# The last unit's down products of layer 1 in two column halves, each with its own bank, add and store

## The diff under test

The last unit's down products are made in two halves of 128 columns, into banks 2 and 3 in place of bank 4. The sum of the first seven units, which bank 4 holds, is added to the residual as soon as it is there. VectorE adds each half for itself, and each half is stored for itself: the first by SyncE, the second by ScalarE. The wait for the store at the end counts both.

```diff
     def pe_down(self, pe, s):
         pe.wait_ge(self.g_taken, s + 1)
-        for j, tile in enumerate(self.tiles(s)):
-            mm = self.nc.tensor.matmul(self.ps_y[:, 0:H], self.g_t[:, s % 2, j * P:(j + 1) * P], self.raw(s)[:, UV1 + j * H:UV1 + (j + 1) * H],
-                                       start=tile == 0, stop=tile == X1 * F1 // P - 1)
-        mm.then_inc(self.y_made, 1)
+        tiles, last = self.tiles(s), s == self.NS - 1
+
+        for ps, first, width in ((self.ps_v, 0, H // 2), (self.ps_g, H // 2, H // 2)) if last else ((self.ps_y, 0, H),):
+            for j, tile in enumerate(tiles):
+                columns = UV1 + j * H + first
+                mm = self.nc.tensor.matmul(ps[:, 0:width], self.g_t[:, s % 2, j * P:(j + 1) * P], self.raw(s)[:, columns:columns + width],
+                                           start=j == 0 if last else tile == 0, stop=j == len(tiles) - 1 if last else s == self.NS - 2 and j == len(tiles) - 1)
+            mm.then_inc(self.y_made, 1)
...
-        sp.dma_start(out, end.y[:]).then_inc(stored, 16)
+        sp.dma_start(out[:, 0:H // 2], end.y[:, 0:H // 2]).then_inc(stored, 16)
...
                 end.act_root(act)
+        act.wait_ge(end.summed, 2)
+        act.dma_start(out[:, H // 2:], end.y[:, H // 2:]).then_inc(stored, 16)
...
         dve.wait_ge(x_kept, 1)
+
+        dve.wait_ge(experts.y_made, experts.NS - 1)
+        chain(dve, nc.vector.tensor_tensor(x_res[:, 1], x_res[:, 1], experts.ps_y[:, 0:H], ALU.add))
         end.dve_sum(dve, x_res[:, 1], x_mix[:])
-        dve.wait_ge(experts.y_made, experts.NS)
         dve.wait_ge(end.added, 1)
-        nc.vector.tensor_tensor(end.y[:], banks[:, 4, 0:H], x_mix[:], ALU.add).then_inc(end.summed, 1)
+        for n, (ps, part) in enumerate(((experts.ps_v, slice(0, H // 2)), (experts.ps_g, slice(H // 2, H)))):
+            dve.wait_ge(experts.y_made, experts.NS + n)
+            nc.vector.tensor_tensor(end.y[:, part], ps[:, 0:H // 2], x_mix[:, part], ALU.add).then_inc(end.summed, 1)
...
-    nc.sync.wait_ge(stored, 16)
+    nc.sync.wait_ge(stored, 32)
```

## What the kernel has to compute

```python
def _moe_forward(x, gate_w, w_gate, w_up, w_down):      # E = 16 experts, d = 256
    ...
    y = jnp.zeros((T, d), x.dtype)
    for e in range(E):
        g = h @ w_gate[e].T
        u = h @ w_up[e].T
        out = jax.nn.silu(g) * u @ w_down[e].T
        y = y + cw[:, e:e + 1].astype(x.dtype) * out
...
xn = _layernorm(x, axis=-1)
x = x + _L1_attn_ref(xn, ...) + _L1_ffn_ref(xn, ...)
```

## Where the time went without the edit

| what | value |
|---|---|
| time, median of 3 runs | 245.26 us |
| the profiled execution's own time | 245.71 us |
| its span, slowest core (core 5) | 243.9 us |
| spans of the 8 cores | 241.9 to 243.9 us |
| granted TensorE clock | 0.996 to 1.000 |
| TensorE busy | 228.5 us (94%) |
| VectorE busy | 136.5 us (56%) |
| ScalarE busy | 126.9 us (52%) |

### Profiler output for the unedited kernel

How to read it: one execution, slowest core, us unless ns; L and a number is a source line. 1 busy time by engine, 2 the same in 40 slices (tenths; PEclk the granted TensorE clock), 3 DMA queues, 4 the chain that set the end, 5 groups by cost and what they waited for, 6 DMA issues and landing times.

```text
span 243.9 us, 5482 instructions; the slowest of 8 cores (241.9 to 243.9 us)
## 1 busy us (share of the span) xinstructions
PE 228.5 (94%) x2074; PEld 160.6 (66%) x2074; DVE 136.5 (56%) x475; ACT 126.9 (52%) x327; POOL 3.4 (1%) x14
## 2 busy tenths in 40 slices
PE   8799979999989998899999799999988999999992
PEld 7677757787665787557665455665775866567672
DVE  2427667685765379695264317144556897921551
ACT  2437977769666678644432142122649768333140
POOL 1000000000000000000000003000000000000000
PEclk9999999999999999999999999999999999999999
DMA  6999999998030512970599999969899550000000
GB/s 180 288 297 310 294 346 334 344 342 294 16 130 0 175 42 80 280 250 0 203 290 318 331 284 326 328 201 302 234 307 327 174 113 3 0 3 0 3 3 30
DMA packets 13799, 47.45 MB, mean 195 GB/s; under 512 B 1336, under 2 KB 6856, under 8 KB 12744
## 3 DMA queue, kind: packets, MB, share of 16 engines
q1 hardware_dynamic: 13480, 46.45, 60.6%
q10 hardware_dynamic: 288, 0.59, 0.8%
HBM read 46.86 MB, written 0.17 MB: 193 GB/s over the span
## 4 chain that ended last, share of the span: by engine, by line
PE 78%; DVE 10%; ACT 5%; issue 3%; DMA 2%; DVEq 0%; ACTq 0%
PE banks L1265 15%; PE banks L1290 6%; PE banks L620 5%; PE banks L611 4%; PE banks L2196 4%; PE banks L2175 3%; PE banks L664 3%; PE banks L2182 3%; PE banks L87 3%; PE banks L632 3%; PE banks L1277 2%; PE banks L642 2%; PE banks L2051 2%; DMA k_x_res<-in_x 2%; PE banks L2060 2%
## 5 line engine op out<-in xcount | busy, mean ns | idle before, releaser
L1265 PE MATMUL banks<-k_raw,l_kv 128*32 128x256 f32 (+1 forms) x640 | 36.8, 381 | 0.0
L678 ACT ACTIVATE k_raw<-k_raw,at_nb 128x256 f32<-128x256 f32 (+1 forms) x64 | 28.4, 446 | 13.3 <-DVE at_nb L701 13.1
L1265 PEld LDWEIGHTS banks<-k_raw,l_kv 128*32 128x32 f32 x640 | 19.6, 110 | 14.5 <-issue 2.5
L1375 DVE TENSOR_TENSOR x_x_g<-l_kv,banks 128x256 f32<-128x256 f32 x20 | 8.4, 420 | 31.3 <-ACT l_kv L1350 31.3
L701 DVE CUSTOM_DVE_ANT_0 k_raw<-banks,k_small 128x256 f32<-128x256 f32 (+1 forms) x64 | 19.0, 353 | 6.2 <-PE banks L634 6.2
L1350 ACT ACTIVATE l_kv<-banks 128x256 f32<-128x256 f32 x20 | 7.7, 386 | 26.5 <-PE banks L1265 26.4
L1290 PE MATMUL banks<-k_raw,x_x_g_t 128*32 128x256 f32 (+1 forms) x320 | 19.1, 379 | 0.0
L711 DVE TENSOR_SCALAR k_raw<-k_raw,at_ri 128x256 f32<-128x256 f32 (+1 forms) x64 | 16.1, 316 | 0.6
L611 PE MATMUL banks<-at_hn_t,k_raw 128*128 128x256 f32 x64 | 15.3, 382 | 0.6 <-DVE at_pt_b L717 0.6
L1290 PEld LDWEIGHTS banks<-k_raw,x_x_g_t 128*32 128x32 f32 x320 | 10.3, 110 | 7.1 <-issue 0.3
L1356 ACT ACTIVATE x_x_g_t<-banks 128x512 f32<-128x512 f32 x10 | 6.0, 597 | 16.0 <-PE banks L1277 16.0
(11 more groups left out here) (367 smaller groups left out, 439.6 us busy)
## 6 DMA issues: line engine op xcount, KB each, us to landing
k_raw<-in_x_w SPq DMA_DIRECT2D x32, 768.0 KB, 13.3
k_raw<-in_x_w SPq DMA_DIRECT2D x6, 1088.0 KB, 12.0
k_raw<-in_wq_tiles SPq DMA_DIRECT2D x4, 512.0 KB, 11.8
k_raw<-in_x_w SPq DMA_DIRECT2D x2, 960.0 KB, 12.9
k_raw<-in_wo_tiles SPq DMA_DIRECT2D x3, 512.0 KB, 12.2
k_raw<-in_in_w SPq DMA_DIRECT2D x1, 1344.0 KB, 9.6
k_raw<-in_in_w SPq DMA_DIRECT2D x1, 1160.0 KB, 12.3
k_raw<-in_delta SPq DMA_DIRECT2D x1, 1024.0 KB, 15.0
```

The lines of the kernel that those rows point to most:

```text
L678: op = self.nc.scalar.activation(p, p, ACT.Exp, scale=-1.0, bias=self.nb[:, u % 2, n:n + 1], accum_out=self.rs[:, u % 2, n:n + 1])
L1265: mm = self.nc.tensor.matmul(self.ps_uv[u % 2][rows, i * 2 * FS0:(i + 1) * 2 * FS0], self.buf["x"][:, c, first:first + Q1], self.moving(tu ...
```

## On the chip

New time over old: 1.0045, so close to no change.

The changed kernel is slower: 246.58 us (median of 18 runs, 245.84 to 249.15) against 245.25 us for the kernel before in as many runs beside it. The ratio is 1.0045, with a 95% interval of 1.003 to 1.0061, which is 1.1 us (0.7 to 1.5). The profiled execution took 246.4 us, its span is 244.6 us on the slowest core (core 0), and the other cores' spans are 242.9 to 244.5 us. The cores were granted 0.993 to 0.999 of TensorE's full clock; before it was 0.996 to 1.000. Every ratio leaves out the few executions in which a lower granted clock or some other disturbance made the time over 1.5% longer (one or two of the 12 or 13 of each kernel in the experiments), while the medians are of all executions, so that a ratio can differ a little from that of the two medians.

What follows compares the result with a forecast made beforehand. The last engine's arrival at the meeting was taken to bound the end: ScalarE after its add wait, store issue and branch path, 0.7 to 1.2 us later, taken as 0.8 us, giving 246.05 us, range 245.2 to 246.7 us.

Steps and rivals of the forecast that it cites:

- the store does not bound the end: End of the kernel: store landed 1.8 us after issue at 240.24 us, span to 243.9 us; VectorE drains last at 242.2 us.
- TensorE loses nearly nothing: Last down products: twelve half matmul records should take about 1.5 to 1.7 us; six 256-column ones took 1.54 us.
- the early add of the bank runs in idle time: Adds before the end: bank 4's early add falls in VectorE's idle time, so VectorE's branch stays near 239.8 us.
- ScalarE's branch moves to 0.7 us behind VectorE's: ScalarE's branch at block end: 239.8 + 0.3 (half add) + 0.4 (issuing its DMA) = 240.5 us.
- The term that was too small: ScalarE's path from branch to meeting: 2.4 to 2.9 us, arriving at 242.9 to 243.4 us instead of VectorE's 242.2.
- The other side that it named: ScalarE's wait before its branch covers the path's 2.4 to 2.9 us; VectorE stays last, 245.2 us; no separate chance given.

## Afterwards

### Why the prediction of a small loss came true, and which term was too small

The main cause is shown. The second half's store was put ahead of ScalarE's branch to the end of the block, and in the changed kernel it takes 2.6 to 3.6 us from that branch until ScalarE's next instruction runs; this time is called its way over the branch below. With the store there, ScalarE branches 0.8 us after VectorE and is the last engine at the meeting, the place at the end of the block where all engines wait for each other, and on which the clearing of the semaphores and the end of the kernel wait. In the kernel before, with nothing changed but that ScalarE issues its one store, the loss was there (246.82 us against 245.51 us, ratio 1.006, 1.0026 to 1.0093). With both half stores issued by SyncE and all else of the change in place it was gone (ratio 0.9978), and so it was with the second half's store left on ScalarE but behind its branch (ratio 1.000).

The prediction, point by point:

- It said that the store does not bound the end, but the engine that arrives last at the meeting, VectorE. That is right: with VectorE's last operations moved behind its branch, into idle time, and the same adds and store, the kernel took 244.06 us against 245.51 us.
- It said that TensorE loses nearly nothing, with 1.5 to 1.7 us for twelve half records. That is right: they took 1.58 us, against 1.54 us for the six whole ones.
- It said that the early add of the bank runs in idle time. It did, for 0.42 us, with 0.88 us idle ahead of it and 1.71 us behind. A wait that it did not name came up: the sum with the mixer's output started 0.31 us after the reciprocal, where it had followed after 0.03 us. Still the last add ended 0.1 us earlier against the matmuls than before, so this cost the end nothing. What caused it was not tried.
- It said that ScalarE's branch moves to 0.7 us behind VectorE's (0.3 us for half an add, 0.4 us for the issue of the store). It was 0.8 us in all 8 cores.
- The term that was too small is the last: for ScalarE's way over the branch it allowed 2.4 to 2.9 us and leaned to the short end, for a loss of 0.8 us. The short end was VectorE's way; ScalarE's own had been 2.6 to 2.9 us in the kernel before, 2.7 us in the mean of 8 cores, and with that the loss would be 0.8 + 2.7 - 2.5 = 1.0 us. In the changed kernel the way took 2.6 to 3.6 us, 3.1 us in the mean, and this lengthening was in no term. By the traces the meeting came 2.58 us after VectorE's branch before and comes 3.99 us after it now, 1.41 us more. Measured was 1.3 us by the medians (246.58 us, where 246.05 us was forecast) and 1.1 us (0.7 to 1.5) by the ratio.
- The other side that it named, that ScalarE covers its way over the branch in the wait ahead of it, did not come: ScalarE waited from 238.3 us (its square root) to 239.9 us and still took 2.6 us behind its branch, in the slowest core. The wait covers the way only if it stands behind the branch. With it there, the branch came at 238.0 us in that kernel's slowest core, and the store could go out at 241.0 us.

The length of the way over the branch is in the traces, the reason for it is not shown. ScalarE's branch has itself a record of 57 ns. The Trainium skill's page "Advanced Engine Details and Errata", section "Control Flow Timing", gives about 51 ns for an unconditional branch, which L101 is in the code. ScalarE's record is near that and VectorE's is 69 ns long, but TensorE's is 1.4 to 1.9 us in the kernel before; and ScalarE's record is 2% of what the branch costs here. The Trainium skill's page "Runtime: NRT & Kernel Launch", section "Instruction fetch mechanics", says that a taken branch whose target is outside the instruction memory's window forces a fetch by DMA before execution can go on. The trace fits with that: between ScalarE's branch at 240.3 us and its drain at 242.9 us, the queue of instructions moved two packets in core 0 of the changed kernel. Whose they were, the trace does not say. The columns are queue, kind, packets, MB and share of the engines:

```profile
q1 hardware_dynamic: 144, 0.07, 8.5%
q10 hardware_dynamic: 144, 0.07, 8.2%
q14 instruction: 2, 0.02, 2.3%
```

The way is this long although the code hints each branch ahead of time (`mark_branch_hint_location`, a BRANCH_PREFETCH_HINT in the trace). This is ScalarE's hint in core 0 of the changed kernel, 5.4 us ahead of its branch.

```profile
L2484 ACTq BRANCH_PREFETCH_HINT  x1: 55/55/55, 234.9 to 234.9; - x1
```

In the kernel before, the hint stood 3.1 us ahead of the branch. This distance does not order the ways: with 5.5 us in the kernel before with its store on ScalarE the mean way was 2.7 us, and with 3.1 us in the changed kernel with both stores on SyncE it was 2.9 us. No run leaves the hints out, so what they save is not known.

Not settled is why the same way differs between kernels. In the mean of 8 cores VectorE's took 2.5 to 2.6 us with the code of the kernel before and 1.9 to 2.1 us with that of the changed one, and ScalarE's 2.7 us and 2.9 to 3.1 us; TensorE's took 1.4 to 2.0 us and 0.5 to 0.7 us in single cores. So it goes with the code, in both directions, and not with who issues the store. VectorE's shorter way accounts for 0.4 us of the 0.5 us by which the changed kernel with both stores on SyncE lay below the kernel before. No run here isolates what in the code does it.

### What to carry to other kernels

At the end of a kernel, read when each engine reaches the last meeting, not when the result is stored: in the slowest core of the changed kernel the store had landed 1.5 us before the engines met, and an end of the adds 0.1 us earlier could not pay for a later arrival of 1.4 us. Look at both, though: once ScalarE's store stood behind its branch, its landing set the end in three of the 8 cores, by 0.1 to 0.3 us. Before an engine gets a late duty, look at what it has to do afterwards; SyncE had no branch behind its store, ScalarE had one of about 3 us. A jump that an engine must take anyway belongs ahead of its last wait, in idle time: for VectorE that alone gained 1.5 us in the kernel before (ratio 0.994, 0.9919 to 0.9962).

### What the hardware showed beside that

Splitting three products of 256 columns into six of 128 cost TensorE next to nothing, 1.58 us against 1.54 us, although it doubles the weight loads: they took 1.42 us for twelve records against 1.17 us for six, at a granted clock of 1.00 (2.4 GHz) in both stretches. These are the two rows of weight loads, each of its kernel's timeline, first the changed kernel's core 0, then core 1 of the kernel before with its store on ScalarE.

```profile
237.84 1.42 PEld L2200 LDWEIGHTS banks<-k_raw,l_x_g_t 128*128 128x128 f32 x12
```

```profile
238.23 1.17 PEld L2196 LDWEIGHTS banks<-k_raw,l_x_g_t 128*128 128x128 f32 x6
```

A half add took 0.28 us where the whole one took 0.42 us, and the half stores landed 1.6 to 1.7 us after their issue in the 8 cores of the changed kernel, where the whole one took 1.7 to 2.0 us in the kernel before: halving the size saved a third of the first and less of the second.
